# GpSimd halves all four pairs of product tiles, instead of three, in the first six feature tiles of a selective scan

### What does this kernel compute?

```python
# adj: 8192x8192, x: 8192x256, all float32
x = x + (adj @ (layernorm(x) @ gnn_weight) + gnn_bias)
h = layernorm(x) @ W_fc1.T + b_fc1
# mamba block on h: 1024 inner features, 16 states
u, z = split(h @ W_in.T)
u = silu(conv4(u) + conv_b)                     # causal, 4 taps
dt, B, C = split(u @ W_xproj.T)
delta = softplus(dt @ W_dt.T + b_dt)
for t in range(8192):                            # for each feature d and state s
    state[d, s] = exp(delta[t, d] * A[d, s]) * state[d, s] + delta[t, d] * u[t, d] * B[t, s]
    y[t, d] = sum_s(state[d, s] * C[t, s])
y = (y + u * D) * silu(z)
out = x + (y @ W_out.T) @ W_fc2.T + b_fc2
```

### What does the change do?

`is_halved` now holds for all four pairs of a feature tile in tiles 0 to 5 (before: for the first three); in tiles 6 and 7 it holds for the first pair alone, as before. `halve_pair` on GpSimd, `sums` on TensorE and the weights of `tensor_work`, and so the places of the adjacency matmuls in `gnn_schedule`, follow from it. A chunk has 26 halvings where it had 20, and 152 transposes of `pr` where it had 176.

```diff
 def is_halved(i):
 
     d, np_ = divmod(i, PAIRS)
-    return np_ // 2 < (3 if d < E - 2 else 1)
+    return d < E - 2 or np_ < 2
```

### What did one profiled run look like?

The page is one execution under the profiler, slowest core; times in us unless marked ns, Lnnn a source line. Parts: engine busy times, 40 slices in busy tenths (PEclk is TensorE's granted clock), DMA queues, the critical chain, the costliest instruction groups (busy, mean ns, idle before and its releaser), DMA issues.

```text
span 4640.3 us, 86685 instructions
## 1 busy us (share of the span) xinstructions
PE 4294.8 (93%) x22400; PEld 3649.0 (79%) x22400; DVE 4116.9 (89%) x5136; ACT 3496.0 (75%) x9388; POOL 3830.2 (83%) x3211
## 2 busy tenths in 40 slices
PE   7989999999999999999999999999999999999974
PEld 6878888787888878788787878878787887878753
DVE  6029999898999989899998989999998998999999
ACT  2048878787887878788787878878787887878885
POOL 1039889888988989898898989988898988989997
PEclk9899999999999999999999999999999999999976
DMA  6444333344443334343333434333343433344300
GB/s 238 151 149 141 127 123 123 111 151 132 138 131 113 127 115 151 129 141 128 111 128 119 151 125 145 124 115 123 124 151 122 144 123 118 121 128 150 103 1 5
DMA packets 311109, 585.93 MB, mean 126 GB/s; under 512 B 34736, under 2 KB 34992, under 8 KB 309968
## 3 DMA queue, kind: packets, MB, share of 16 engines
q1 hardware_dynamic: 310480, 578.99, 38.2%
HBM read 562.08 MB, written 16.78 MB: 125 GB/s over the span
## 4 chain that ended last, share of the span: by engine, by line
PE 57%; DVE 14%; POOL 11%; issue 11%; ACT 5%; DVEq 1%; DMA 1%; ACTq 0%; POOLq 0%; SPq 0%
PE g L1074 21%; PE m L1175 9%; PE y L1094 8%; PE m L1202 8%; POOL bx L459 8%; DVE hx L860 8%; PE m L1127 3%; ACT bc L738 3%; DVE pr L869 2%; PE m L1224 2%; POOL pr L474 1%; ACT hx L605 1%; PE m L1143 1%; PE m L1119 1%; PE m L1238 1%
## 5 line engine op out<-in xcount | busy, mean ns | idle before, releaser
L860 DVE TENSOR_TENSOR_SCAN hx<-hx,bx 128x512 f32<-128x512 f32 x2048 | 2492.5, 1217 | 104.4 <-ACT hx L605 57.7
L459 POOL TENSOR_TENSOR bx<-du,bc 128x1024 f32<-128x1024 f32 x1024 | 2450.2, 2393 | 61.7 <-ACT bc L738 29.4
L1074 PE MATMUL g<-adj_sb,sup_sb 128*128 128x256 f32 x8192 | 1942.3, 382 | 2.2 <-DVE x1n L849 1.1
L605 ACT ACTIVATE hx<-delta,a_neg 128x256 f32<-128x256 f32 x4096 | 1789.8, 469 | 66.1
L1074 PEld LDWEIGHTS g<-adj_sb,sup_sb 128*128 128x128 f32 x8192 | 1510.0, 191 | 207.0 <-issue 20.6
L869 DVE TENSOR_TENSOR pr<-hx,bc 128x512 f32<-128x512 f32 x2048 | 1376.8, 672 | 112.8 <-PE y L1094 112.8
L1094 PE MATMUL y<-ident,pr 128*128 128x128 f32 x5632 | 785.8, 283 | 148.6 <-issue 73.4
L1094 PEld LDWEIGHTS y<-ident,pr 128*128 128x128 f32 x5632 | 688.6, 146 | 254.1 <-issue 109.7
L474 POOL TENSOR_TENSOR pr<-pr 128x512 f32<-128x512 f32 x640 | 813.3, 1271 | 1.3 <-DVE pr L869 1.0
L601 ACT ACTIVATE state<-hx 128x2 f32<-128x2 f32 x2044 | 338.1, 165 | 560.8 <-DVE pr L869 536.1
L1202 PE MATMUL m<-xc,wc 128*128 128x256 f32 x2048 | 486.0, 380 | 1.1 <-ACT uraw L641 1.1
(11 more groups left out here) (96 smaller groups left out, 3144.4 us busy)
## 6 DMA issues: line engine op xcount, KB each, us to landing
adj_sb<-adj_g SPq DMA_DIRECT2D x1024, 256.0 KB, 2.9
sup_sb<-support SPq DMA_DIRECT2D x1024, 256.0 KB, 3.4
delta<-x_tok SPq DMA_DIRECT2D x16, 512.0 KB, 3.7
support<-ysb SPq DMA_DIRECT2D x16, 512.0 KB, 2.9
xin<-x_fm SPq DMA_DIRECT2D x32, 256.0 KB, 2.6
out<-ob SPq DMA_DIRECT2D x32, 256.0 KB, 2.0
bc<-w_in_t SPq DMA_DIRECT2D x2, 2048.0 KB, 11.8
bx<-w_out SPq DMA_DIRECT2D x2, 1024.0 KB, 9.8
```

What stands on the lines that cost most here:

```text
L459: pool.tensor_tensor(bx[:, k:k + 2, :].rearrange("p s (a t) -> p (s a) t", a=2), v, bc[:, 0, np_:np_ + 2, :].rearrange("p s (a t) -> p (s ...
L605: ins = act.activation(hx_bank[i % HX_RING][:, a * T:(a + 1) * T], delta[:, d, :], ACT.Exp, scale=a_neg[:, n:n + 1])
L860: dve.tensor_tensor_scan(hx, hx, bx[:, i % BX_RING, :], 0.0, ALU.mult, ALU.add).then_inc(scan_done, 1)
L1074: ins = pe.matmul(g_bank[:, f * T:(f + 1) * T], sup_sb[:, r % RING, kt % KL * F + f * P:kt % KL * F + (f + 1) * P], adj_sb[:, r % RING, kt ...
```

### What were the times without the change?

| what | before |
|---|---|
| median of three runs | 4651.93 us |
| the profiled execution's own time | 4642.1 us |
| its span in the profile | 4640.3 us |
| TensorE busy | 4294.8 us, 93% |
| VectorE busy | 4116.9 us, 89% |
| GpSimd busy | 3830.2 us, 83% |
| ScalarE busy | 3496.0 us, 75% |
| transposes of the sum over states (L1094) | 5632 |
| halvings on GpSimd (L474) | 640 |
| chain that ended last, by engine | PE 57%, DVE 14%, POOL 11%, issue 11%, ACT 5% |

### What did the forecast say?

TensorE was taken to set most of the pace, VectorE and GpSimd close behind; after the change GpSimd's 131.7 us plus 4.3 us of waits give 136.0 us a chunk, 10 us more in all: 4662 us, range 4600 to 4715 us.

### Did it help?

Slower: a run takes 1.9% more time than it did.

With the fourth pair halved too in tiles 0 to 5 the kernel takes 4741.17 us (median of four runs) against 4650.87 us before: a ratio of 1.0193, 95% interval [1.0179, 1.0207]. That is 90 us, or 2.8 us a chunk, slower.

A forecast was written before the change was run, and what follows sets the result against it.

The forecast's parts named there:

- TensorE sets the pace, and the transposes are worth 84 us: TensorE, busy 128.6 us a chunk, sets most of the pace; 24 fewer transposes gain 2.6 us a chunk, 84 us over 32.
- GpSimd comes to 126.8 us of work a chunk and 4.8 us of pauses: On GpSimd, six added halvings cost 7.6 us a chunk; busy time plus these pauses make 131.7 us that can't be compressed.
- Some 4.3 us a chunk of GpSimd's other waits stay: Of GpSimd's 11.7 us a chunk spent on others' events, 4.3 us stay, giving 136.0 us a chunk, 0.3 us more.
- the case for a faster kernel: GpSimd's input buffers absorb the delay, its waits shrink to 1.4 us a chunk: 4568 us; chance of faster 0.37.
- the stop of TensorE for a late halving: TensorE takes halved tiles in order, so a late halving in the six tiles stops the adjacency matmuls behind it; no separate size.
- the prediction's balance of a chunk: GpSimd's 131.7 us plus 4.3 us of waits make 136.0 us a chunk, 0.3 us more than before, 10 us in all.

### Why was the prediction wrong?

It forecast a slowdown of 10 us, 4662 us with a range from 4600 to 4715 us. The direction was right, though hardly more than by luck, as it gave a chance of 0.46 to slower and of 0.37 to faster. The size was not: 4741 us, 90 us more.

- **TensorE sets the pace, and the transposes are worth 84 us.** Right, and more than that: with the 24 transposes taken from TensorE and nothing given to GpSimd (the second halves of these products left out of the sum) the kernel took 4535 us, 108 us less.
- **GpSimd comes to 126.8 us of work a chunk and 4.8 us of pauses between an input product and the small addition behind it.** Right as a sum: 127.3 us and 68.4 / 14.4 = 4.7 us were measured.
- **Some 4.3 us a chunk of GpSimd's other waits stay, and this gives the time.** This is the step that failed. In the change these waits were (2000 - 1837.9 - 68.4) / 14.4 = 6.5 us; the case for a faster kernel wanted them at 1.4 us. The prediction took 4.3 us as a mean over the chunk. It named the stop of TensorE for a late halving, but gave it no place and no price of its own. In the kernel that does as much work on both engines but in which TensorE needs no new halving (GpSimd adds constants, and the second halves are left out of the sum), the same waits were 4.5 us, and it took 4661 us, 17 us more than before. So the prediction's balance of a chunk, 10 us more, describes that kernel and not the change: 1.0193 - 1.0038, or 72 of the 90 us, come with the dependence on the new halvings.

The main cause is two of the six new halvings, those of tiles 4 and 5, which end after TensorE, working in order, has come to their sum. With these two alone the kernel took 4738 us (ratio 1.0197), the same as the whole change; with the four of tiles 0 to 3 alone it took 4631 us (0.9967), faster than before; with tiles 0 to 4 it took 4665 us (1.0048). In the change TensorE stands still 66.6 us in 14.4 chunks where it never waited for GpSimd before, 45.3 us of it at tiles 4 and 5. When TensorE's sum of these two pairs was moved two slots later, with ScalarE's copy behind it, these 45.3 us fell to 8.0 us and the time to 4679 us: some 54 of the 90 us were back. Moved later in all six tiles, the sums brought waits for product buffers and for ScalarE's copy instead, and the kernel took 4755 us.

How the stops turn into 90 us is followed only in part. Behind these sums stands the work that the next chunk waits for, its B, C and dt products. VectorE waits 35.8 us in 14.4 chunks for the softplus made from them, which it never did before; but with the two halvings of tiles 4 and 5 alone it waited only 4.8 us for it, at the same time of the kernel, so this wait is not what carries the loss.

Part of the price is the clock. With the two halvings alone, behind a stop of 2.03 us in tile 5, TensorE's granted clock was 0.50, 1.2 GHz, and rose again about 5 us later; four transposes, four dt products and 20 adjacency matmuls there took 0.5, 0.9 and 1.4 us more than they do at 2.4 GHz. The Trainium skill, "TensorE: Matmul & The Clock Gate", section "What's actually happening", has the array's clock at either 1.2 or 2.4 GHz and nothing between; the windows that show 0.50 and 1.00 agree. In the busy shares this hides as work: TensorE was busy 128.6 us a chunk before and 1846.1 / 14.4 = 127.9 us after, 0.7 us less for 24 transposes that are worth 2.6 us. The mean granted clock over the whole span gives an estimate of the size, the span times what is missing to 1. It comes to 195 us before (0.958) and 256 us with the two halvings alone (0.946), 61 us more of that kernel's 93. From the kernel with tiles 0 to 4 (0.964) to the change (0.953) it comes to 55 us more, of 67. It is an upper bound, as a slow stretch costs nothing where TensorE is not what the others wait for. The share of the clock was not taken away in a run of its own, so it is read from the traces, not shown by experiment.

It could have been seen before, for tile 5. At slot 50 of the kernel before, TensorE begins the sum of tile 5's last units at 2044.25 us, and comes to its fourth pair 0.44 us later, while GpSimd's slot 51, where the new halving goes, begins at 2044.92 us, behind a subtraction (L486) of the next chunk's preparation, and a halving takes 1.27 us. That makes it 1.5 us late; the stops measured there were 2.0 us with the two halvings alone and 1.2 us in the change. Tile 4's halving is not late by itself (0.9 us in all when added with tile 5's alone), only behind the halvings added before it.

A second cost was not priced either. VectorE's two softplus instructions with both inputs in SBUF, L914 and L921, took 1141 + 898 = 2039 ns in the mean before and 1068 + 1172 = 2240 ns after, 0.2 us more four times a chunk, 26 us in all. One L914 took 2.49 us beside an L459 of GpSimd of 2.37 us, which began 0.42 us before it, where the shortest take 0.67 us. The Trainium skill, "SBUF — State Buffer", section "SBUF: two separate sides", says that such an instruction and one of GpSimd that reads SBUF exclude each other for the whole instruction; the 2.49 us agree. It isn't the main cause: with new halvings in tiles 0 to 3 alone the two took 1235 + 1165 = 2400 ns, and that kernel was faster than before.

Left open: how GpSimd additions that nobody waits for, given to it alone, cost 110 us (4753 us). TensorE's wait for the old halvings behind them is 1.9 us a chunk of it; the two softplus instructions of VectorE took 2612 ns there instead of 2039 ns, 73 us in all, if all of it counts. The two may overlap, and neither was taken away in a run. Open too is the rest of the change's 90 us that did not come back with the later sums.

### What carries over to other kernels?

When work moves from one engine to another that has idle time, the balance of busy times gives only the case without new waits. For every moved result, set the time at which the consumer comes to it beside the time at which the producer's list can deliver it, slot by slot, in the trace of before; where it is late, price the stop by what stands behind it in the consumer's list. The length of the stop alone is a poor price: here 0.8 us a chunk of stop went with 2.1 us of loss at one place, and 2.1 us with 1.2 us at another. A switch for a whole range of tiles can hide harmful places among useful ones: here four of the six new halvings gained 0.33%, and two lost 2.26%.

### What did the hardware show that was not expected?

TensorE's clock fell behind stops of 1.2 to 4.4 us, but not behind all of them. With the halvings of tiles 4 and 5 alone, after 2.03 us of waiting the windows show 0.50 and 0.58, then 1.00, and the clock was low within 3 us behind every one of the 14 stops at tile 5 (1.4 to 2.1 us). With tiles 0 to 4, where the stops at tile 4 were longer (2.2 to 2.3 us), it was low behind only 3 of 14. Behind a wait of 1.43 us in the changed kernel (at 2052 us) the next eight matmuls took 1.89 us, as they do at full clock. So the length of a stop did not tell whether the clock fell; what stood before and behind it was different too, and what decides was not isolated. The kernel with four new halvings in the last two tiles (ratio 1.0441), where the clock was low behind each of its 14 longest stops (4.4 us), had a granted clock of 0.939 over its span against 0.958 before.
